# Moving the value, key and idle-transpose work of a fused attention and MLP layer on TensorE, with one normalisation and five small transfers

**Profile.** How to read it: one execution, slowest core, us unless ns; L and a number is a source line. 1 busy time by engine, 2 the same in 40 slices (tenths; PEclk the granted TensorE clock), 3 DMA queues, 4 the chain that set the end, 5 groups by cost and what they waited for, 6 DMA issues and landing times.

```text
span 181.2 us, 3735 instructions; the slowest of 8 cores (176.7 to 181.2 us)
## 1 busy us (share of the span) xinstructions
PE 158.4 (87%) x1355; PEld 109.4 (60%) x1355; DVE 112.2 (62%) x268; ACT 95.3 (53%) x204; POOL 67.8 (37%) x114
## 2 busy tenths in 40 slices
PE   6259999969968699999999789697799999999992
PEld 5147695734623345445454435262799999999991
DVE  0397239678688487997998569248627555554221
ACT  3258513732764578696777656591753333442211
POOL 8992056006831021340512073350004666554400
PEclk9958999999999999999999999999699999999999
DMA  6899200477837460091829406715004610000003
GB/s 133 186 339 323 94 0 24 147 141 186 169 103 179 124 166 0 3 325 30 285 34 361 140 0 158 252 36 203 0 0 119 143 45 0 4 0 0 4 0 116
DMA packets 11711, 20.70 MB, mean 114 GB/s; under 512 B 2557, under 2 KB 5117, under 8 KB 11565
## 3 DMA queue, kind: packets, MB, share of 16 engines
q1 hardware_dynamic: 11504, 20.42, 40.0%
q10 hardware_dynamic: 189, 0.04, 0.1%
HBM read 18.32 MB, written 2.10 MB: 113 GB/s over the span
## 4 chain that ended last, share of the span: by engine, by line
PE 58%; DMA 15%; issue 7%; DVE 7%; POOL 4%; ACT 3%; SPq 3%; DVEq 0%; ACTq 0%; POOLq 0%
PE banks L1338 17%; PE banks L1350 8%; PE banks L1211 6%; PE banks L1234 6%; PE banks L1184 6%; DMA q_stack<-neg_max_t 5%; DMA x_in<-in_x_keys 4%; DMA q_rows<-q_rows_dram 3%; PE banks L1077 2%; DMA k_rows_dram<-k_parts 2%; PE banks L1251 2%; PE banks L1084 1%; DMA q_rows_dram<-q_parts 1%; PE banks L1240 1%; PE banks L1214 1%
## 5 line engine op out<-in xcount | busy, mean ns | idle before, releaser
L914 DVE CUSTOM_DVE_ANT_0 masked<-banks,mask 128x1024 bf16<-128x1024 f32 (+3 forms) x64 | 45.9, 751 | 12.6 <-PE banks L1184 12.1
L695 ACT ACTIVATE probs<-banks 128x512 f32<-128x512 f32 (+3 forms) x88 | 40.8, 527 | 18.4 <-PE banks L1214 10.3
L1211 PE MATMUL banks<-q_stack,k_stack 115*128 115x512 bf16 (+1 forms) x96 | 29.0, 330 | 2.8 <-DMA q_stack<-neg_max_t 2.7
L1184 PE MATMUL banks<-k_stack,q_stack 112*128 112x512 bf16 (+1 forms) x96 | 24.9, 326 | 4.4 <-DVE maxima L914 3.3
L1338 PE MATMUL banks<-xn_hi,up_hi 128*128 128x256 f32 (+1 forms) x88 | 25.1, 285 | 0.0
L1338 PE MATMUL banks<-xn_lo,up_hi 128*128 128x256 f32 (+1 forms) x88 | 24.9, 283 | 0.0
L1338 PE MATMUL banks<-xn_hi,up_lo 128*128 128x256 f32 (+1 forms) x88 | 24.9, 283 | 0.0
L564 POOL CAST wd_hi<-wd_raw 128x512 fp32r<-128x512 f32 (+1 forms) x8 | 9.7, 1207 | 27.6 <-PE banks L1350 27.6
L1234 PE MATMUL banks<-probs,v_all 128*32 128x256 f32 (+7 forms) x448 | 18.1, 291 | 0.0
L1211 PEld LDWEIGHTS banks<-q_stack,k_stack 115*128 115x128 bf16 x96 | 9.2, 97 | 14.5 <-ACT probs L695 6.1
L566 POOL TENSOR_TENSOR wd_lo<-wd_raw,wd_hi 128x512 fp32r<-128x512 f32 (+1 forms) x11 | 14.7, 1338 | 8.6 <-ACT wd_hi L732 8.0
(11 more groups left out here) (135 smaller groups left out, 289.2 us busy)
## 6 DMA issues: line engine op xcount, KB each, us to landing
up_raw<-in_wgu_t SPq DMA_DIRECT2D x10, 512.0 KB, 5.9
wd_raw<-in_wd_t SPq DMA_DIRECT2D x10, 256.0 KB, 3.2
x_in<-in_x_keys SPq DMA_DIRECT2D x8, 256.0 KB, 7.6
q_rows<-q_rows_dram SPq DMA_DIRECT2D x8, 192.0 KB, 4.3
k_stack<-k_rows_dram SPq DMA_DIRECT2D x6, 192.0 KB, 4.5
w_in<-in_wqkv_t SPq DMA_DIRECT2D x1, 1024.0 KB, 12.1
wo_in<-in_wo_t SPq DMA_DIRECT2D x4, 256.0 KB, 3.9
k_rows_dram<-k_parts SPq DMA_DIRECT2D x2, 384.0 KB, 3.6
```

Source lines behind the costliest of these rows:

```text
L695: act.activation(probs[:, (NS * n + j) % PRING, at:at + cols], ring_ps[i % ERING][:, 0:cols], ACT.Exp, scale=SCALE).then_inc(ring_read, 1)
L914: dve.tensor_tensor_reduce(masked[:, i % MRING, 0:w], max_ps[:, b0:b0 + w], mask[:, SEQ - w:], 1.0, NEG, ALU.add, ALU.max, maxima[:, n % 2 ...
L1184: mm = pe.matmul(max_ps[:, b0 + k0:b0 + k1], q_stack[s][0:STACK, g * GCOLS:(g + 1) * GCOLS], k_stack[0:STACK, n, k0:k1], start=True, stop= ...
L1211: mm = pe.matmul(ring_ps[i % ERING][:, at:at + cols], k_stack[0:STACKM, n, t * P:(t + 1) * P], q_stack[s][0:STACKM, q0:q0 + cols], start=T ...
```

**Starting point.**

| | before |
|---|---|
| time, median of 3 runs | 184.5 us (184.33 to 184.82) |
| profiled execution, its own time | 183.3 us |
| span of its slowest core | 181.2 us (all cores 176.7 to 181.2) |
| TensorE matmul busy | 158.4 us, 87% |
| VectorE, ScalarE, GpSimd busy | 112.2, 95.3, 67.8 us |
| chain that ended last | PE 58%, DMA 15%, issue 7%, DVE 7%, POOL 4%, ACT 3%, sync queue 3% |

**Computes.**

```python
# x: (2, 1024, 512); 32 query heads, 8 key/value heads, 16 wide; inner width 1376
def attn(x):                        # x is the layer-normed input
    q, k, v = heads(x @ Wq.T), heads(x @ Wk.T), heads(x @ Wv.T)
    q, k = rope(q), rope(k)         # x * cos + rotate_half(x) * sin
    logits = where(causal, q @ k.T / sqrt(16), lowest)     # k, v shared by 4 query heads
    return (softmax(logits) @ v) @ Wo.T
def mlp(x):
    return (silu(x @ w_gate.T) * (x @ w_up.T)) @ w_down.T
x = x + attn(layernorm(x))
x = x + mlp(layernorm(x))
```

**Patch.** Keys are projected in pairs of tiles between the turns, instead of the first half in one piece and the second in two pairs after the last turn. Values are computed with tokens on the partitions at once, instead of with channels on the partitions, copied and turned. The idle transposes become 28 at the start, 9 after the first tile and 15 after the second (12, and 3 after each of five tiles, before), and 14 are added ahead of the second layer norm's turns. The sine products of k0 and q0 and q0's last part move from GpSimd to VectorE, in a new order. The transfers of the negated maxima of heads 3 to 7 are issued by the sync engine instead of ScalarE, and the sync engine no longer waits for them to land before it issues the next weights. The third pair of heads is normalised on GpSimd ahead of the split of the down weights, VectorE prepares its sums ahead of the first split of the up weights, and it is projected two units later.

```diff
-SOON = (2, 3)
+SOON = (1, 2, 3)
+SP_NEGS = 3
-        vt_ps = [ps[:, s, :] for s in (6, 7)]
-        v_ps = [ps[:, s, :] for s in (4, 5)]
+        v_ps = [ps[:, s, :] for s in (6, 7)]
...
-                         (NKV - 1, 3): (2, 0), (NKV - 1, 5): (2, 1)}
+                         (NKV - 1, 5): (2, 0), (NKV - 1, 7): (2, 1)}
...
+            def load_neg(n):
+                s = n % SLOTS
+                sp.wait_ge(ring_read, RING_AT["turn", n, 0] + 1)
+                sp.dma_start(q_stack[s][STACK:STACKM, :].rearrange("m (g c) -> m g c", c=GCOLS), neg_max_t[:, :]
+                             ).then_inc(neg_in[s], 16)
...
             load_wo(1)
+            load_neg(SP_NEGS)
             load_q(3)
             for n in range(2, NKV):
-                if n + 1 < NKV:
-                    sp.wait_ge(neg_in[(n + 1) % SLOTS], neg_count(n + 1))
+                if SP_NEGS < n + 1 < NKV:
+                    load_neg(n + 1)
...
             set_picks()
-            sin_part(0)
-            sin_part(1)
             last_part(0)
-            last_part(1)
...
+                if n >= 2 and n % 2 == 0:
+                    normalise_pair(n // 2 - 1)
                 for i in DOWN_AT.get(n, ()):
                     split_down(i)
-                if n >= 2 and n % 2 == 0:
-                    normalise_pair(n // 2 - 1)
...
-                act.wait_ge(ring_read, i + 1)
-                act.dma_start(q_stack[s][STACK:STACKM, :].rearrange("m (g c) -> m g c", c=GCOLS), neg_max_t[:, :]
-                              ).then_inc(neg_in[s], 16)
+                if n < SP_NEGS:
+                    act.wait_ge(ring_read, i + 1)
+                    act.dma_start(q_stack[s][STACK:STACKM, :].rearrange("m (g c) -> m g c", c=GCOLS), neg_max_t[:, :]
+                                  ).then_inc(neg_in[s], 16)
...
             rotate(0)
+            sin_part(0)
+            add_sin(0)
             rotate(1)
-            add_sin(0)
+            rest(0)
+            rotate(2)
+            sin_part(1)
             add_sin(1)
-            rest(0)
-            rest(1)
-            rotate(2)
             sin_part(2)
             add_sin(2)
+            rest(1)
             rest(2)
+            last_part(1)
             last_part(2)
...
-                    if (n, g) == (0, 7):
+                    if (n, g) == (0, 6):
                         rest(3)
-                    if (n, g) == (0, 6):
+                    if (n, g) == (0, 5):
                         last_part(3)
...
-            split_up(0)
             move_sums(LAST_PAIR - 1)
             for a in range(OT):
                 invert_half(LAST_PAIR - 1, a)
-            for i in range(1, USPLIT):
+            for i in range(USPLIT):
                 split_up(i)
...
+            def keys(t, k):
+
+                half, at = t // (ST // HALVES), t % (ST // HALVES) * P
+                pe.wait_ge(x_moved, t + 2)
                 pe.wait_ge(w_loaded[0], 16)
+                mm = pe.matmul(k_ps[half][:, at:at + 2 * P], w_in[:, W_AT["k"], k, :], xn_t[:, k, t * P:(t + 2) * P],
+                               start=(k == 0), stop=(k == KT - 1))
+                if k == KT - 1 and (t + 2) % (ST // HALVES) == 0:
                     mm.then_inc(qk_done, 1)
...
+            def values(t):
+
+                c, at = t // (ST // HALVES), t % (ST // HALVES) * KROWS
+                pe.wait_ge(x_moved, ST)
                 pe.wait_ge(w_loaded[W_PIECE_OF[W_AT["v"]]], 16)
                 if c:
+                    pe.wait_ge(rotated, ROPE_AT["q", 1] + 1)
+                for k in range(KT):
+                    mm = pe.matmul(v_ps[c][:, at:at + KROWS], xn_t[:, k, t * P:(t + 1) * P], w_in[:, W_AT["v"], k, :],
+                                   start=(k == 0), stop=(k == KT - 1))
+                if (t + 1) % (ST // HALVES) == 0:
+                    mm.then_inc(v_done, 1)
...
-            VALUES_AFTER = {3: (0,), 2: (1,), 1: (2,), 0: (3,)}
-            KEYS_AFTER = {5: (0,), 6: (1, 2), 7: (3,)}
+            VALUES_AFTER = {3: 4, 2: 5, 1: 6, 0: 7}
+            WARM_AFTER = {0: 9, 1: 15}
+            KEYS_AFTER = {2: (0, (0, 1)), 3: (0, (2, 3)), 4: (2, (0, 1)), 5: (2, (2, 3)), 7: (4, (0, 1, 2, 3))}
             pe.wait_ge(ident_set, 2)
-            keep_warm(12)
+            keep_warm(28)
             for t in range(ST):
                 turn_x(t)
-                if t < 5:
-                    keep_warm(3)
-                for k in KEYS_AFTER.get(t, ()):
-                    keys(0, k)
-            queries(0, 0, ST // HALVES)
-            late_keys(ST - 4)
+                keep_warm(WARM_AFTER.get(t, 0))
+                if t == 6:
+                    queries(0, 0, ST // HALVES)
+                if t in KEYS_AFTER:
+                    first, ks = KEYS_AFTER[t]
+                    for k in ks:
+                        keys(first, k)
             queries(0, ST // HALVES, ST)
-            late_keys(ST - 2)
+            for k in range(KT):
+                keys(ST - 2, k)
             queries(1)
-            for k in range(KT):
-                values_by_rows(0, k)
+            for t in range(ST // HALVES):
+                values(t)
             first_keys(0)
             first_queries()
+            first_keys(1)
             queries(2)
-            first_keys(1)
...
-                for k in VALUES_AFTER.get(g, ()):
-                    values_by_rows(1, k)
+                if g in VALUES_AFTER:
+                    values(VALUES_AFTER[g])
             last_rows_again(0)
-            turn_values(0)
...
-            turn_values(1)
...
             project(LAST_PAIR, 1).then_inc(y_done, 1)
+            stay_warm(14)
             for a in range(OT):
                 turn_x2(a)
             stay_warm(6)
```

More of the change, by code:

```diff
@@ L235, in build @@
         by_sin = [x_in[:, RRING + s, :] for s in range(RRING)]
-        values_t = [x_in[:, 2 * RRING + c, :] for c in range(HALVES)]
         x_loaded = [sem(f"x_loaded{t}") for t in range(ST)]
@@ L262, in build @@
         q_first_copied = sem("q_first_copied")
-        vt_done = sem("vt_done")
-        vt_copied = sem("vt_copied")
         v_done = sem("v_done")
@@ L269, in build @@
         late_done = sem("late_done")
-        sin_done = sem("sin_done")
         sin_soon = sem("sin_soon")
@@ L482, in identity @@
                                    pattern=[[-1, P]], channel_multiplier=1).then_inc(ident_set, 1)
[L484 to L495, removed]
             def late_rotation(r):
@@ L670, in copy_neg_first @@
                                ).then_inc(neg_first_copied, 1)
-            def copy_vt(c):
-                act.wait_ge(vt_done, c + 1)
-                act.activation(values_t[c], vt_ps[c], ACT.Copy).then_inc(vt_copied, 1)
             def copy_v(c):
@@ L744, in _ @@
             part(0, 0)
+            part(0, 1)
             part(1, 0)
-            part(0, 1)
+            part(2, 0)
             part(1, 1)
-            part(2, 0)
             part(2, 1)
-            copy_vt(0)
             copy_k_first(0)
@@ L757, in _ @@
             move_q(4)
+            copy_v(0)
             move_q(5)
@@ L760, in _ @@
             part(LATE[0], 1)
-            copy_vt(1)
-            copy_v(0)
+            copy_v(1)
             copy_neg_first(0)
             copy_neg_first(1)
-            copy_v(1)
             for what, n, e in RING:
@@ L889, in add_sin @@
                 w = CHUNK if ROPES[r][0] == "k" else OWN
[L890 to L893, removed]
+                dve.wait_ge(sin_soon, r + 1)
                 dve.wait_ge(cos_done, r + 1)
@@ L1078, in turn_x @@
                 mm.then_inc(x_turned, 1)
-            def keys(c, k):
-                pe.wait_ge(x_moved, ST // HALVES)
+            def keys(t, k):
+                half, at = t // (ST // HALVES), t % (ST // HALVES) * P
+                pe.wait_ge(x_moved, t + 2)
                 pe.wait_ge(w_loaded[0], 16)
[L1083 to L1091, removed]
-                for k in range(KT):
-                    mm = pe.matmul(k_ps[1][:, at:at + 2 * P], w_in[:, W_AT["k"], k, :], xn_t[:, k, t * P:(t + 2) * P],
-                                   start=(k == 0), stop=(k == KT - 1))
-                if t + 2 == ST:
+                mm = pe.matmul(k_ps[half][:, at:at + 2 * P], w_in[:, W_AT["k"], k, :], xn_t[:, k, t * P:(t + 2) * P],
+                               start=(k == 0), stop=(k == KT - 1))
+                if k == KT - 1 and (t + 2) % (ST // HALVES) == 0:
                     mm.then_inc(qk_done, 1)
@@ L1127, in first_queries @@
                         mm.then_inc(q_first_done, 1)
-            def values_by_rows(c, k):
+            def values(t):
+                c, at = t // (ST // HALVES), t % (ST // HALVES) * KROWS
+                pe.wait_ge(x_moved, ST)
                 pe.wait_ge(w_loaded[W_PIECE_OF[W_AT["v"]]], 16)
-                cols = slice(c * CHUNK, (c + 1) * CHUNK)
                 if c:
[L1133 to L1136, removed]
+                    pe.wait_ge(rotated, ROPE_AT["q", 1] + 1)
```

(7 more changed lines are left out.)

**Estimate beforehand.** The prediction took the change to act in three places, each bounded by a chain of waits rather than an engine's total work. Its sum was 184.5 - 2.4 - 1.4 - 1.3 = 179.4 us, range 177.0 to 182.0.

**After the run.** Run time went down by 2.7%.

| | before | after |
|---|---|---|
| time, median | 184.66 us (184.33 to 184.94) | 178.83 us (178.14 to 180.34) |
| ratio to before, 95% interval | 1 | 0.973 (0.969 to 0.978) |
| profiled execution, its own time | 183.3 us | 178.5 us |
| spans of the eight cores, profiled | 176.7 to 181.2 us, mean 179.0 | 173.1 to 176.7 us, mean 174.9 |

The medians lie 5.8 us apart; the ratio stands for 4.9 us of 184.7. From the page after: the span, the busy time of TensorE and VectorE, and the chain by engine.

A forecast was written before the change was run, and what follows sets the result against it.

The forecast's parts named there:

- The front: Projections ahead of the heads: shortened order has q0 and the keys' second half ready about 2.6 us sooner; counted 2.4 us.
- The forecast's way to slower: Idle transposes after two tiles at low clock push turns back 2 us, later maxima land late: 185.5 us; chance slower 0.05.
- The normalisation: Seventh and eighth heads: TensorE's wait for the normalisation behind a down-weight split on GpSimd should vanish, 1.4 us.
- The second layer norm: Ahead of its turns: fourteen idle transposes should keep up TensorE's granted clock, 0.80 and 0.50 before; about 1.3 us.
- The sync queue: Maxima issued by the sync queue free ScalarE, in a stretch where TensorE has hardly a gap: 0.

**Why the prediction came true, and where its terms were off.**

The forecast was 179.4 us; the kernel took 178.83. The direction and the total held, in part by luck: the term for the front came out right although its sum does not follow from the lines, and it was earned only with the idle transposes (transposes whose results nobody reads, run to keep TensorE busy) that the forecast had listed as a danger; another term was too large. Measured causes: the front (the order of keys, queries, values and sine products together with dense idle transposes) 1.3% or 2.3 us, the normalisation of the third pair 0.9% or 1.7 us, and the late idle transposes 0.3% (added alone) to 0.6% (taken away), about 0.6 to 1.1 us. Together that is 2.5 to 2.8%, against 2.7% for the whole change; by an estimate from the intervals of the runs each of these figures is uncertain by 0.3 to 0.8%.

**The front: 2.4 us forecast, from the shorter order behind the last turn.** The size held: with the old front put back, the ratio to the kernel before rose from 0.973 to 0.986 (the intervals, 0.969 to 0.978 and 0.980 to 0.992, do not meet), which is 2.3 us, and the first exponential of head 1, the second of eight heads, moved from 58.1 to 60.1 us on the mean of eight cores.

The sum behind it did not hold. The forecast had q0, the first block of queries, ready 2.6 us sooner by the order alone. In the kernel before, the chain of the slowest core goes on from the last turn (the transposes of the last tile of x) with a piece of the first half of the keys, k0:

```profile
20.35 0.44 PE banks L1077 x4
20.78 0.86 PE banks L1084 x2
```

Behind this piece come both halves of q0 and the keys of tiles 4 and 5, so that q0 is ready 4.4 us after that turn. The change takes away the piece (0.86 us) and the first half of q0 (0.89 us), but the keys of tiles 4 and 5 stay there, with the second half of q0: 2.6 us on all eight cores. The order is thus worth 1.75 us, and q0 was ready 1.9 us sooner on the mean (23.3 instead of 25.3 us). Yet head 0's first exponential came 2.6 us sooner (46.8 instead of 49.4 us) and head 1's 2.4 us. What the rest came from, behind q0, was not taken apart: the earlier rotation of k0, the sine products on VectorE and the shorter value work all lie there. So far it is luck that the term comes out at 2.4 us.

The mechanism, too, was half of it: the forecast credited the order, and listed the idle transposes after the first two tiles as its strongest way to a slower kernel. Four kernels show that both are needed. With the rest of the change kept, the new order with the sparse idle transposes of before (12 at the start, then 3 after each of five tiles) had a ratio of 0.989, no better than 0.986 with the whole old front. The dense ones alone (28, then 9 and 15 after the first two tiles), put into the kernel before, had 0.998 (0.995 to 1.001), too little to tell from nothing. Only both together gave 0.973. The rows show why. In the new order key products stand between the turns, and where TensorE runs at half pace the first of them takes 1.71 us instead of 0.87; the turns slip, and on one such core the last of them ended at 23.1 us instead of 20.2. On the mean that loss was as large as the gain: q0 was ready at 25.3 us with the new order and sparse idle transposes, as in the kernel before. In the old order the turns had slack, since they waited for normalised tiles, so pace alone bought little: q0 at 24.8 us.

**The forecast's way to slower did happen, on three cores.** These are stretches of TensorE alone (window, length, busy, granted clock, DMA share, GB/s) in the kernel after, first core 0, then core 2:

```profile
9.00:11.00 2.00, 0.19 (x2) 1.00 1.04 345
11.00:14.00 3.00, 3.00 (x18) 0.57 1.05 302
...
9.00:11.00 2.00, 0.19 (x2) 1.00 1.05 222
11.00:14.00 3.00, 3.00 (x26) 1.00 0.96 345
```

On cores 0, 1 and 4 the granted clock was 0.53 to 0.58 from 11 to 14 us, close to the lower level of 1.2 GHz, after TensorE had stood idle for 2.1 to 2.9 us ahead of the second tile's turns; on the other five, after 1.6 to 2.4 us, it was 1.00, so the length of the pause alone does not tell which. The 15 idle transposes took 3.1 to 3.2 us there instead of 1.64, and the last turn ended at 21.75 us instead of 20.1 to 20.2. So the price, forecast as 2 us, was about 1.6 us, and it was paid on three of eight cores only (on two and on one of eight in the two other kernels that ran the dense idle transposes). On the slowest of the three, core 0, head 1 began only 1.2 us sooner than on the slowest core before; there the clock fell a second time, to 0.56 from 52 to 55 us, and on no other core of this kernel did it fall so late in the front. That TensorE's clock is held down by default and released by activity is what the Trainium skill says ("TensorE: Matmul & The Clock Gate", section "What's actually happening"). The trace agrees: on core 0 the granted clock rose from 0.57 over 0.80 to 1.00 between 11 and 18 us, while TensorE was busy without a gap.

**The normalisation: 1.4 us forecast.** Right in size and mechanism: TensorE waited for a normalisation that stood behind a split on GpSimd. From head 6's first exponential to the second layer norm's first turn all eight cores took 25.9 to 26.0 us before and 24.44 or 24.45 after. With that part alone the same stretch took 24.4 to 24.6 us and the kernel 181.94 us, ratio 0.991, beside 183.65. The wait was on TensorE's path and nothing behind it took it back.

**The second layer norm: 1.3 us forecast, from a granted clock of 0.80 and 0.50 in two stretches.** This term was too large. The rows came from the slowest core, and the forecast took its clock for that of the kernel. Before the change, six of eight cores kept 2.4 GHz there and needed 52.4 us from the first turn to the end; the two on which the clock fell needed 53.4 and 53.6. In the four kernels without the late idle transposes TensorE stood idle for 2.06 us ahead of the first turn on all 32 cores, and the clock fell on 11 of them, each of which lost about 1.0 us; in the four with them the pause was 0.53 us, and it fell on none of 32. The time is that of the slowest core, so such a loss counts only on a core that is late anyway: in three of the four kernels without them the slowest core of the profiled execution was one that had it. Hence 0.6 us when they were added alone (0.997, 0.9935 to 1.0002) and 1.1 us when they were taken away (0.979 instead of 0.973, with overlapping intervals): that they help the time is likely, and by how much stays open.

**The sync queue: 0 forecast.** The mean shows nothing against it: the stretch from head 1 to head 6 took 39.9 us both before and after, and 39.9 to 40.3 us in all other kernels, whichever engine issued the transfers. Inside it something moved. From one head's first exponential to the next it takes 8.0 us at this point; where ScalarE issued the maxima, head 6 came 0.6 to 1.2 us late on 8 of 32 cores and head 4 on none, and where the sync engine did, head 4 came 0.1 to 1.2 us late on 15 of 32 and head 6 on none. That would fit the other half of the forecast's way to slower, maxima that land late behind the sync queue's loads, but what head 4 waited for is not shown, and the queue was not tried alone.

**What to carry to other kernels.**

Work that keeps an engine at full pace and an order that uses this pace can each be worth too little to measure and 1.3% together, so test such a pair as a pair. A row of the slowest core may be that core's luck: read the same stretch on all cores before it becomes a term of the sum. When an order is shortened, add up what still stands behind the last wait, not only what has moved ahead of it. On a program whose time is that of its slowest core, taking away a loss that strikes one core in three can show in the time even when most cores never had it; here its size, 0.3 to 0.6%, stayed close to the noise.

**What the runs showed of the hardware that was not expected.**

The granted clock can read 1.00 where TensorE runs at half pace. Core 1 of the kernel after with the early idle transposes of before (PE, PEld, DVE, ACT, POOL busy, granted clock, DMA share, GB/s):

```profile
11.00:14.00 3.00, 2.78 (x13) 2.38 (x13) 2.89 (x13) 1.73 (x5) 3.00 (x13) 1.00 1.07 322
```

In and just behind this stretch its chain has a tile's four turns at 1.12 us and three idle transposes at 0.64 us, as core 0 of the same execution has them (1.11 and 0.64 us) with a granted clock of 0.50; at full pace 15 of them took 1.64 us. Six of the eight cores read so; durations, not the granted clock, told the pace. The Trainium skill warns that the clock events of such traces are not to be trusted one by one ("TensorE: Matmul & The Clock Gate", section "Seeing it yourself"), and this row agrees.

A normalisation on VectorE was stretched while GpSimd filled memory. The timelines of core 0 and core 7 of the kernel after, and GpSimd's fill on core 7 (start us, us, engine, line, operation, operands):

```profile
8.89 1.86 DVE L824 TENSOR_SCALAR xn<-x_in,mean_var,rstd 128x512 f32<-128x512 f32 x1
...
8.14 2.62 DVE L824 TENSOR_SCALAR xn<-x_in,mean_var,rstd 128x512 f32<-128x512 f32 x1
...
8.67 1.80 POOL L565 MEMSET probs<- 128x2048 bf16 x1
```

Elsewhere the same instruction takes 0.55 us. On all eight cores of this kernel it started between 8.14 and 9.71 us and ended between 10.75 and 10.76 us, 0.3 us after the fill, and TensorE could not turn tile 1 before 10.8 us, so that the time at which x had landed did not matter. In the kernel before with the dense idle transposes one core started it at 10.58 us, after the fill, and it took 0.55 us. The Trainium skill says that GpSimd shares its SBUF interfaces with VectorE, with contention for some kinds of VectorE instruction ("GPSIMD Engine Reference", section "Specifications"). The rows agree with that, but no run moved the fill, so the cause is not shown.
